# A graph layer and a mixture of experts on eight cores: first loads reordered, weights split early, groups drained one by one

## The diff under test

Transfers: each chunk's x is issued together with its adjacency (x 0, adjacency 0, x 1, adjacency 1, ...), where x had been one chunk ahead. The ring of x has 6 places for 8. The four quarters of the expert weights get a buffer of their own, `w_in`, of one quarter, and are loaded at chunks 2, 6, 10 and 13; each waits until the one before has been split. The joined tiles are loaded at chunks 3 to 6 instead of 1, 3, 5 and 7.

ScalarE normalises x of chunk k ahead of the adjacency of chunk k (before: adjacency k+1 after x of k). Weight quarters are split at chunks 3, 7, 11 and 14, on ScalarE and VectorE. VectorE takes, for each chunk, the mask, the statistics of chunk k+2, the low part of x, and then the low part of the adjacency; the last masks of the joined tiles are scaled and joined one chunk earlier. TensorE multiplies 36 blocks of zeros at the start instead of 24.

The drain: norm, degree, inverse degree and scale are computed for one group at a time, the counts are copied by ScalarE instead of VectorE, and the groups' steps are put between the low parts of the joined tiles.

```diff
-X_RING = 8
+X_RING = 6
-TILE_LOAD_AT = (1, 3, 5, 7)
+TILE_LOAD_AT = (3, 4, 5, 6)
-OTHERS_LOAD_AT = 6
-OWN_LOAD_AT = 10
-W_LOAD_AT = (13, 15)
-SIGNS_AT = (2, 4, 6, 7)
+W_LOAD_AT = (2, 6, 10, 13)
+OTHERS_LOAD_AT = 7
+OWN_LOAD_AT = 12
+SIGNS_AT = (3, 5, 6, 7)
+W_HIGH_AT = (3, 7, 11, 14)
+W_LOW_AT = (3, 7, 11, 14)
-SCALE_MASK_AT = (11, 11, 13, 14)
-JOIN_AT = (12, 12, 14, 15)
+SCALE_MASK_AT = (11, 11, 12, 13)
+JOIN_AT = (12, 12, 13, 14)
-WARM_UP = 24
+WARM_UP = 36
...
+        w_in = sb("w_in", [P, TILE])
...
             def load_w(q):
-                sp.wait_ge(xn_lo_ready, CHUNKS - X_RING + 2 * q + 2)
-                sp.dma_start(w_place(q), w_quarter(w_exp, q)).then_inc(w_landed[q], 16)
-
-            load_x(0)
+                if q > 0:
+                    sp.wait_ge(w_lo_ready, q)
+                sp.dma_start(w_in[:, :], w_quarter(w_exp, q)).then_inc(w_landed[q], 16)
+
             for k in range(CHUNKS):
-                if k + 1 < CHUNKS:
-                    load_x(k + 1)
+                load_x(k)
                 load_adj(k)
+                if k in W_LOAD_AT:
+                    load_w(W_LOAD_AT.index(k))
                 if k in TILE_LOAD_AT:
                     load_tile(TILE_LOAD_AT.index(k))
...
-            pool.wait_ge(bounded, SHARED)
-            inverse_norms(groups_of(0)).then_inc(inverse_ready, 1)
+            for g in BATCHES[0]:
+                pool.wait_ge(bounded, g + 1)
+                inverse_norm(g).then_inc(inverse_ready, 1)
...
+            def count_of(g):
+                act.wait_ge(bounded, SHARED)
+                nc.scalar.activation(count[:, g:g + 1], agg_m[g][:, D:D + 1], ACT.Copy).then_inc(counted, 1)
...
-            high(0)
             for k in range(CHUNKS):
                 normalise_x(k)
-                if k + 1 < CHUNKS:
-                    high(k + 1)
+                high(k)
+                if k in W_HIGH_AT:
+                    w_high(W_HIGH_AT.index(k))
...
             for k in range(CHUNKS):
                 masks(k)
-                low(k)
                 if k + 2 < CHUNKS:
                     statistics_x(k + 2)
                 low_x(k)
+                low(k)
+                if k in W_LOW_AT:
+                    w_low(W_LOW_AT.index(k))
...
-            w_low(0)
-            w_low(1)
             low(CHUNKS)
-            w_low(2)
             low(CHUNKS + 1)
             bound_counts()
-            counts()
-            w_low(3)
+            degree_of(0)
+            inverse_degree(0)
+            scale_of_masked(0)
+            add_first(0)
+            degree_of(1)
+            add_masked(0)
+            inverse_degree(1)
+            statistics(0)
+            scale_of_masked(1)
+            variance(0)
             low(CHUNKS + 2)
-            degrees()
-            inverse_degrees()
-            add_first(0)
             add_first(1)
-            add_masked(0)
+            degree_of(2)
+            add_masked(1)
+            inverse_degree(2)
+            statistics(1)
+            scale_of_masked(2)
+            variance(1)
+            normalise(0)
+            low(CHUNKS + 3)
             add_first(2)
-            statistics(0)
-            add_masked(1)
-            variance(0)
-            low(CHUNKS + 3)
-            statistics(1)
+            normalise(1)
             add_masked(2)
-            variance(1)
             statistics(2)
-            normalise(0)
             variance(2)
-            normalise(1)
             turn_low(0)
             normalise(2)
             turn_low(1)
```

More of the change, by code:

```diff
@@ L277, in combined_by @@
             return PAIR * (n + 1)
-        def w_place(q):
-            return x_in[:, 2 * q:2 * q + 2, :].rearrange("p k e -> p (k e)")
         def w_quarter(t, q):
@@ L305, in load_w @@
             def load_w(q):
-                sp.wait_ge(xn_lo_ready, CHUNKS - X_RING + 2 * q + 2)
-                sp.dma_start(w_place(q), w_quarter(w_exp, q)).then_inc(w_landed[q], 16)
-            load_x(0)
+                if q > 0:
+                    sp.wait_ge(w_lo_ready, q)
+                sp.dma_start(w_in[:, :], w_quarter(w_exp, q)).then_inc(w_landed[q], 16)
             for k in range(CHUNKS):
-                if k + 1 < CHUNKS:
-                    load_x(k + 1)
+                load_x(k)
                 load_adj(k)
+                if k in W_LOAD_AT:
+                    load_w(W_LOAD_AT.index(k))
                 if k in TILE_LOAD_AT:
                     load_tile(TILE_LOAD_AT.index(k))
-                if k in W_LOAD_AT:
-                    load_w(W_LOAD_AT.index(k))
                 if k == OTHERS_LOAD_AT:
@@ L326, in _ @@
                     sp.dma_start(x1[:, :, :], x_own).then_inc(own_landed, 16)
-            for q in range(len(W_LOAD_AT), W_QUARTERS):
-                load_w(q)
             for g in range(G):
@@ L373, in pick_rows, with inverse_norm @@
                                             pattern=[[-1, PAIRS], [0, P]], channel_multiplier=1).then_inc(rows_step, 1)
-            def inverse_norms(groups):
-                return nc.gpsimd.tensor_tensor(inv_norm[:, groups], count_least[:, groups],
-                                               minus_half[:, 0:groups.stop - groups.start], ALU.pow)
+            def inverse_norm(g):
+                return nc.gpsimd.tensor_tensor(inv_norm[:, g:g + 1], count_least[:, g:g + 1], minus_half[:, 0:1], ALU.pow)
             def inverse_deviation(g):
@@ L392, in _ @@
                     pool.wait_ge(bound_joined, 1)
-                    inverse_norms(slice(JOINED, G)).then_inc(inverse_joined, 1)
+                    inverse_norm(JOINED).then_inc(inverse_joined, 1)
                 if k == B_LOW_AT:
@@ L444, in w_high @@
                 act.wait_ge(w_landed[q], 16)
-                nc.scalar.activation(w_quarter(w_hi, q), w_place(q), ACT.Copy).then_inc(w_hi_ready, 1)
+                nc.scalar.activation(w_quarter(w_hi, q), w_in[:, :], ACT.Copy).then_inc(w_hi_ready, 1)
+            def count_of(g):
+                act.wait_ge(bounded, SHARED)
+                nc.scalar.activation(count[:, g:g + 1], agg_m[g][:, D:D + 1], ACT.Copy).then_inc(counted, 1)
             def turn_high(g):
@@ L478, in _ @@
                     b_high()
-            w_high(0)
-            w_high(1)
             high(CHUNKS)
             pair_rows()
-            w_high(2)
             high(CHUNKS + 1)
-            w_high(3)
+            for g in BATCHES[0]:
+                count_of(g)
             high(CHUNKS + 2)
@@ L552, in w_low @@
                 dve.wait_ge(w_hi_ready, q + 1)
-                nc.vector.tensor_tensor(w_quarter(w_lo, q), w_place(q), w_quarter(w_hi, q).bitcast(F32), ALU.subtract
+                nc.vector.tensor_tensor(w_quarter(w_lo, q), w_in[:, :], w_quarter(w_hi, q).bitcast(F32), ALU.subtract
                                         ).then_inc(w_lo_ready, 1)
@@ L565, in bound_counts, with degree_of, inverse_degree, scale_of_masked @@
                                             ).then_inc(bounded, 1)
[L567 to L571, removed]
+            def degree_of(g):
                 dve.wait_ge(counted, SHARED)
[L573 to L583, removed]
+                dve.wait_ge(inverse_ready, g + 1)
+                nc.vector.scalar_tensor_tensor(degree[:, g:g + 1], count[:, g:g + 1], inv_norm[:, g:g + 1],
+                                               agg[g][:, D:D + 1], ALU.mult, ALU.add).then_inc(degree_ready, 1)
+            def inverse_degree(g):
+                dve.wait_ge(degree_ready, g + 1)
+                nc.vector.reciprocal(inv_degree[:, g:g + 1], degree[:, g:g + 1]).then_inc(inv_degree_ready, 1)
+            def scale_of_masked(g):
+                dve.wait_ge(inv_degree_ready, g + 1)
+                nc.vector.tensor_tensor(masked_scale[:, g:g + 1], inv_degree[:, g:g + 1], inv_norm[:, g:g + 1], ALU.mult
                                         ).then_inc(masked_scale_ready, 1)
@@ L597, in add_masked @@
             def add_masked(g):
-                dve.wait_ge(masked_scale_ready, 1)
+                dve.wait_ge(masked_scale_ready, g + 1)
                 dve.wait_ge(added_first, g + 1)
@@ L604, in add_joined @@
             def add_joined():
-                dve.wait_ge(inv_degree_ready, 2)
+                dve.wait_ge(inv_degree_ready, G)
                 nc.vector.scalar_tensor_tensor(x1[:, JOINED, :], agg[JOINED][:, 0:D], inv_degree[:, JOINED:G],
@@ L698, in _ @@
                 for i in range(TILES):
+                    if k == JOIN_AT[i]:
+                        join(i)
+                for i in range(TILES):
                     if k == SCALE_MASK_AT[i]:
                         scale_mask(i)
-                for i in range(TILES):
-                    if k == JOIN_AT[i]:
-                        join(i)
                 if k == GATE_LOW_AT:
                     gate_low()
-            w_low(0)
-            w_low(1)
             low(CHUNKS)
-            w_low(2)
             low(CHUNKS + 1)
             bound_counts()
-            counts()
```

(20 more changed lines are left out.)

## The computation

```python
def gnn(cur, incidence_m):
    mask = incidence_m > 0
    head = mask.astype(incidence_m.dtype)
    head = head / jnp.maximum(jnp.sqrt(jnp.sum(head * head, axis=-1, keepdims=True)), EPS)
    inc = incidence_m + head
    return (inc @ cur) / jnp.sum(inc, axis=-1, keepdims=True)

def ffn(x, W_gate, b_gate, W_thr, b_thr, W_exp, b_exp):
    gate_logits = softmax(x @ W_gate + b_gate)
    thresholds = sigmoid(x @ W_thr + b_thr) * 0.25
    adapted = gate_logits - thresholds
    weights = adapted * (adapted >= 0)
    weights = weights / where(sum(weights) == 0, 1, sum(weights))
    ex_out = einsum('td,edf->etf', x, W_exp) + b_exp[:, None, :]
    return einsum('etf,te->tf', ex_out, weights)

x = x + gnn(layernorm(x), adj)
x = x + ffn(layernorm(x), ...)
```

## The kernel as it stood

| | before |
|---|---|
| time, median of 3 runs | 123.17 us (122.03 to 123.71) |
| the profiled execution: its own time | 123.31 us |
| the profiled execution: span of its slowest core, core 0 | 121.8 us (120.1 to 121.8 over the cores) |
| mean granted TensorE clock, core 0 | 0.957 (0.957 to 0.986 over the cores) |
| busy: PE, DVE, ACT, POOL | 91%, 72%, 49%, 38% |
| chain of waits, share of the span | PE 72%, DVE 9%, issue 5%, DMA 5%, ACT 4%, POOL 1% |
| moved by DMA | 15.92 MB, 131 GB/s in the mean |

### Its profile

How to read it: one execution, slowest core, us unless ns; L and a number is a source line. 1 busy time by engine, 2 the same in 40 slices (tenths; PEclk the granted TensorE clock), 3 DMA queues, 4 the chain that set the end, 5 groups by cost and what they waited for, 6 DMA issues and landing times.

```text
span 121.8 us, 2540 instructions; the slowest of 8 cores (120.1 to 121.8 us)
## 1 busy us (share of the span) xinstructions
PE 110.9 (91%) x778; PEld 101.0 (83%) x778; DVE 88.2 (72%) x167; ACT 59.1 (49%) x103; POOL 46.0 (38%) x93
## 2 busy tenths in 40 slices
PE   3991999999999999999999979973999999999990
PEld 1331999999999999999999979973999888888880
DVE  1429359697947697899999999698216387885572
ACT  4039349999959999657599734200120700200000
POOL 4263164648648468868681003618102000000000
PEclk9999599999999999999999999997559999999999
DMA  2999999889999959760050320000000000001201
GB/s 72 228 219 230 225 392 403 261 239 296 205 279 409 349 170 295 197 219 0 0 170 11 78 94 5 0 0 0 0 0 0 8 0 0 3 0 43 86 0 43
DMA packets 6925, 15.92 MB, mean 131 GB/s; under 512 B 1144, under 2 KB 1656, under 8 KB 6912
## 3 DMA queue, kind: packets, MB, share of 16 engines
q1 hardware_dynamic: 6912, 15.76, 42.8%
HBM read 15.23 MB, written 0.52 MB: 129 GB/s over the span
## 4 chain that ended last, share of the span: by engine, by line
PE 72%; DVE 9%; issue 5%; DMA 5%; ACT 4%; POOL 1%; SPq 1%; DVEq 0%; ACTq 0%; POOLq 0%
PE bank L816 17%; PE bank L762 12%; PE bank L764 11%; PE bank L763 11%; PE bank L767 7%; PE bank L766 7%; DMA adj_in<-adj_shared 5%; PE bank L813 3%; DVE adj_lo L518 2%; ACT x_in L418 2%; ACT w_hi L445 2%; DVE x L682 2%; DVE w_lo L553 1%; PE bank L794 1%; DVE xn_lo L505 1%
## 5 line engine op out<-in xcount | busy, mean ns | idle before, releaser
L762 PE MATMUL bank<-xn_hi,adj_hi 128*128 128x258 f32 x128 | 38.3, 299 | 4.9 <-DVE xn_lo L505 2.7
L764 PE MATMUL bank<-xn_hi,adj_lo 128*128 128x258 f32 x128 | 37.5, 293 | 0.0
L763 PE MATMUL bank<-xn_lo,adj_hi 128*128 128x256 f32 x128 | 37.3, 291 | 0.0
L762 PEld LDWEIGHTS bank<-xn_hi,adj_hi 128*128 128x128 f32 x128 | 25.7, 201 | 5.9 <-issue 5.9
L766 PE MATMUL bank<-xn_hi,mask 128*128 128x258 f32 x96 | 27.5, 286 | 0.0
L767 PE MATMUL bank<-xn_lo,mask 128*128 128x256 f32 x96 | 27.4, 286 | 0.0
L764 PEld LDWEIGHTS bank<-xn_hi,adj_lo 128*128 128x128 f32 x128 | 25.6, 200 | 0.0
L763 PEld LDWEIGHTS bank<-xn_lo,adj_hi 128*128 128x128 f32 x128 | 25.6, 200 | 0.0
L418 ACT ACTIVATE x_in<-x_in,shift,rstd 128x256 f32<-128x256 f32 x32 | 18.1, 615 | 4.7 <-POOL shift L357 4.7
L767 PEld LDWEIGHTS bank<-xn_lo,mask 128*128 128x128 f32 x96 | 18.6, 193 | 0.0
L766 PEld LDWEIGHTS bank<-xn_hi,mask 128*128 128x128 f32 x96 | 18.5, 193 | 0.0
(11 more groups left out here) (85 smaller groups left out, 142.1 us busy)
## 6 DMA issues: line engine op xcount, KB each, us to landing
adj_in<-adj_shared SPq DMA_DIRECT2D x16, 384.0 KB, 8.2
x_in<-x_all SPq DMA_DIRECT2D x16, 256.0 KB, 9.6
adj_tile<-adj_joined SPq DMA_DIRECT2D x4, 512.0 KB, 10.9
x_in<-w_exp SPq DMA_DIRECT2D x4, 512.0 KB, 5.0
x<-x_own SPq DMA_DIRECT2D x1, 512.0 KB, 9.1
out<-x SPq DMA_DIRECT2D x4, 128.0 KB, 1.9
work<-b_exp SPq DMA_DIRECT2D x2, 8.0 KB
gate_raw<-gate SPq DMA_DIRECT2D x1, 9.0 KB, 7.3
```

Source lines behind the costliest of these rows:

```text
L762: nc.tensor.matmul(agg[g][:, 0:DX], a_hi, x_hi, start=start, stop=False)
L763: nc.tensor.matmul(agg[g][:, 0:D], a_hi, x_lo, start=False, stop=False)
L764: mm = nc.tensor.matmul(agg[g][:, 0:DX], a_lo, x_hi, start=False, stop=stop)
```

## A guess before measuring

The prediction took TensorE, busy 91% of the span, to bound the kernel. From 123.2 us it took 4.2 for the drain and added 0.7 for the start: 119.7 us, range 117.0 to 123.2.

## On the chip

Run time went up by 11.5%.

The change made the kernel slower: 137.5 us against 123.4 us, a ratio of 1.1155 (95% interval 1.0899 to 1.1412). The profiled execution took 135.78 us; its slowest core, core 2, has a span of 134.3 us, and the cores lie between 128.5 and 134.3 us.

A forecast was written before the change was run, and what follows sets the result against it.

The forecast's parts named there:

- the load order: At the start, 0.9 MB more adjacency and weights, less 0.5 MB of tile, queued before an x: 1.5 us later.
- the start: Before and in the first chunks: low clock worth 1.7 us removed, set against a late x; about +0.7 us net.
- The rival: Chunks 3 to 7: weights, signs and tiles crowd ScalarE and transfers, TensorE's wait repeats; about 126 us; slower has chance 0.09.
- the early wait: Near the start, VectorE's statistics wait for a later x ahead of the low parts; TensorE waits 2 to 3 us.
- The clock: Near the start, TensorE's clock falls again after its wait of 2 to 3 us; no separate size given.
- The drain: After the sixteen chunks: a low-part wait 0.8, a wait for normalised rows 1.1 and low clock 2.3 gone: 4.2 us.
- the shorter of two waits for low parts: After the sixteen chunks, TensorE's second wait for the joined tiles' low part, about 0.8 us, taken as gone.
- the longer: After the sixteen chunks, TensorE's first wait for the joined tiles' low part, 1.4 us, kept because VectorE is full.
- The wait for the first normalised rows: After the sixteen chunks, TensorE's wait of 1.1 us for these rows, taken as gone.
- the powers on GpSimd: After the sixteen chunks: 3.03 us over three groups before any moves; singly a group costs about a third, 1.0 us.
- the granted clock of the drain's end: From 86 to 92 us the clock of 0.61 costs about 2.3 us, taken as gone.
- The longer warm-up: At the start, twelve more zeros last 2.6 us, ending at 11.5: first product no earlier, but at full clock.

## Afterwards

### Why the prediction was wrong

The forecast was 119.7 us, faster; the kernel took 137.5 us where it had taken 123.4. Below, x k is the part of x that belongs to chunk k, a low part is what VectorE subtracts out of a float32 operand before TensorE can multiply it, and turn k is VectorE's work for chunk k, in which it also takes the statistics of x k+2.

**The main cause: the loads of x are issued too late.** The change puts the load of x k behind the adjacency of chunk k-1, where it had stood ahead of it, and it puts loads of weights into the same queue that wait until a buffer of one quarter is free. One engine issues these transfers, in the order of its program; in the slowest core it stood 15.3 us in three waits for that buffer, up to 8.5 us each, with the next x behind it. x 7 was issued at 27.3 us there instead of 14.1, VectorE waited 6.5 us for it, and TensorE 4.9 us. With the weight loads moved to where the buffer is nearly free anyway (2.1 us of waiting left) the kernel took 128.8 us; with x one chunk ahead as well, 126.6. So the order of the queue is worth 10.9 us. The Trainium skill (DMA: Bandwidth & Descriptors, Anatomy of one DMA) says that a semaphore wait happens on the issuing sequencer before dispatch, not in the DMA engines. The trace agrees: nothing was issued between the adjacency at 22.30 us and the weights at 26.36 us.

**The second cause: the volume.** Before, all four quarters of the weights (2 MB) were issued after 44 us. Now two of them go out in the first 30 us, at 3.9 and 26.4 us in the slowest core, where the DMA share is 0.8 to 1.0. With only a sixteenth of the weights transferred the kernel of the change took 129.5 us, and the kernel with the weights' loads moved and x one chunk ahead 120.7 us: 8.0 and 5.9 us less. Order and volume together make the 16.8 us between 137.5 and 120.7; some 2 us of it count to either. The low parts of the weights on VectorE are 1.3 us more: 119.4 us with those shrunk too, which is about the time forecast for the whole change.

**The step that failed: the load order was sized at one chunk.** The forecast saw statistics that wait for an x queued behind more bytes, but it priced this once, at x 3: 1.5 us later, TensorE waiting 2 to 3 us, +0.7 us for the start. That place was about right: x 3 came 0.8 us later, TensorE waited 1.3, 1.2 and 0.6 us up to 22.4 us in the slowest core, and chunk 3's products began 1.2 us later than before (median of the eight cores; 1.9 us between the slowest cores). What was not done was to go on from chunk to chunk, and to count the waits of the engine that issues beside the bytes ahead of an x. The load of x k now waits for the low part of chunk k-5 (before: k-6) and, at three chunks, for a weight split one or two turns later still, while its statistics are due in turn k-2: x 14 goes out only after a split of turn 11 and is due in turn 12. The sum held nothing for this in chunks 3 to 14, and there the time was lost. By the medians of the chunks' first products the kernel was 1.3 us behind the one before at chunk 4, 7.1 at chunk 6, still 7.1 at chunk 11, and 15.0 at chunk 15. TensorE's two long waits, 4.9 and 4.2 us in the slowest core, stood at chunks 5 and 12. The sixteen chunks took 74.0 us instead of 60.1.

**The rival was named and mispriced.** The forecast gave 0.09 to slower, and named as its strongest way a repeat of the early wait in chunks 3 to 7, with 126 us. The repeat came at chunk 5, and again at chunk 12, which it had not named. The transfers were crowded, as it had said; ScalarE was not: in the slowest core it waited 28.5 us (4.7 before) for the shift that follows from x's statistics.

**The clock.** The forecast let the clock fall after the early wait. It did not: it was granted at 1.00 from 12 to 30 us, with TensorE idle 1.2 and 0.6 us in between. It fell behind the long waits, to 0.82 and 0.84 in the stretches from 30 to 50 us, and to 0.79 and 0.70 from 67 to 80 us. The products of chunks 5 and 12 took 5.9 and 6.4 us there, where those of chunks 4 and 6 took 3.7 and 3.6: some 5 us on top of the waits. The Trainium skill (TensorE: Matmul & The Clock Gate, Part 1) gives the clock gate two states, 1.2 and 2.4 GHz; the trace of before agrees nearly, with products 0.21 us apart in the low stretch and 0.12 us in the others.

**The drain was right in its size, and not in every term.** Forecast 4.2 us less, measured 4.5 us: from the end of the chunks to the first expert product 17.3 us before and 12.8 after, medians of the eight cores. On core 0, whose rows the forecast had used, it was 18.4 us, so 5.6 us less: 2.9 us of idle TensorE and 2.7 us of low clock. The forecast held the shorter of two waits for low parts (0.7 us) for gone and kept the longer (1.4 us), because two weight splits move to the last chunks; both left the drain. Waits of 1.0 and 0.4 us for low parts stand ahead of the last two chunks instead, where VectorE is busy without a break from 73 to 86 us; that the splits cause them is not shown. The wait for the first normalised rows went from 1.1 to 0.2 us, the powers on GpSimd from 3.03 to 1.59 us, and the granted clock of the drain's end from 0.61 to 1.00.

**The start.** The longer warm-up ended at 11.62 us, as forecast (11.5), and the chunks began at full clock. The first product, forecast to come no earlier, came 1.1 us later (medians). With the statistics behind the low parts again it came 1.4 us sooner, but the kernel still took 135.3 us in one run: the order on VectorE, which the forecast had made the reason of the early wait, is worth about 2 us of the whole.

What stays open: how the order's 10.9 us divide between the weights' waits and x's lost lead. Each undone alone gave back 8.7 and 7.4 us, the second in one run; x 7 was issued at 26.7 us in the kernel after, at 22.1 with the weights' loads moved, and at 16.1 with x one chunk ahead, whether the weights' loads were moved or not (medians of the eight cores).

### What to carry to other kernels

A load that waits for its buffer holds back every load behind it in the program of the engine that issues them: here three such waits made 15.3 us. When loads are moved, write down for each, over all iterations, what it waits for, when it can be issued, and when its first reader is due; pricing one iteration is not enough. A load that waits belongs where an earlier load has already waited as long: three weight loads moved by one or two chunks gave back 8.7 us. And before bytes are moved earlier, look at the DMA share of the stretch that they go to: here 2 MB of weights, for which TensorE had not waited when they came after 44 us (share 0.3 from 50 to 72 us), cost 6 to 8 us when half of them went to the first 30 us, where it was 0.8 to 1.0.

### What the runs showed of the hardware

The drain, which waits for no transfer, took 12.8 us on all eight cores in the kernel after and in seven variants of it that left the drain as it was, while the chunks, which wait for them, took 71.7 to 77.2 us over the cores of one execution of the kernel after (60.1 to 61.3 before). So the cores' spans of 128.5 to 134.3 us, against 120.1 to 121.8 before, spread in the stage that waits for transfers. Three powers on GpSimd, one column each, took 1.59 us together where one over three columns had taken 3.03 us; spans on that engine are rough, and no run isolated why.
